# Three small moves between attention and the experts: order of work on GpSimd, a store cut into blocks, padding rows stored by the plain queue

## What was changed

Three things are changed. GpSimd does its 32 additions of x1 first, and the wait for the router's weights and their split come behind them, still in the output stage. The one store of x1 to `out`, issued at the start of the router stage, becomes eight stores of four tiles, issued by SyncE in the output stage between its loads; for that the loop over the loads is written out. The blank rows are stored by SyncE with plain DMAs, whose row it reads from `pad_row`, where GpSimd used to issue indirect DMAs after its scatters.

```diff
@@ stage_output
+            def store_rows(j):
+                sp.wait_ge(x1_ready, X1_0 + OB * (j + 1))
+                sp.dma_start(out[0:NTOK, :].rearrange("(n p) d -> p n d", p=P)[:, OB * j:OB * (j + 1), :],
+                             rows_sb[:, :].rearrange("p (n d) -> p n d", d=PAY)[:, OB * j:OB * (j + 1), 0:D]
+                             ).then_inc(x1_stored, 16)
...
-            with sp.Fori(1, NTILE // OB) as i:
+            for i in range(1, NTILE // OB):
                 for u in range(OB):
                     load(i * OB + u, u, lambda k: True)
+                if i >= 2:
+                    store_rows(i - 2)
+            store_rows(NTILE // OB - 2)
+            store_rows(NTILE // OB - 1)
             sp.wait_ge(rw_in, 160)
             sp.wait_ge(blank_ready, 2)
...
             pool.memset(rw2[:, :, :], 0.0).then_inc(rw2_zeroed, 1)
-            pool.wait_ge(rw_in, 160)
-            pool.tensor_copy(rw1_hi[:, :], rw1[:, :]).then_inc(rw1_split, 1)
-            pool.wait_ge(rw1_split, 1)
-            pool.tensor_tensor(rw1_lo[:, :], rw1[:, :], rw1_hi[:, :].bitcast(F32), ALU.subtract)
             pool.wait_ge(x_back, 16)
             with pool.Fori(0, NTILE) as n:
                 pool.wait_ge(gated_ready, n + (GATED_0 + 1))
                 x1 = rows_sb[:, ds(n * PAY, D)]
                 pool.tensor_tensor(x1, x1, gated[:, :], ALU.add).then_inc(x1_ready, 1)
+            pool.wait_ge(rw_in, 160)
+            pool.tensor_copy(rw1_hi[:, :], rw1[:, :]).then_inc(rw1_split, 1)
+            pool.wait_ge(rw1_split, 1)
+            pool.tensor_tensor(rw1_lo[:, :], rw1[:, :], rw1_hi[:, :].bitcast(F32), ALU.subtract)
@@ stage_router
         def _(sp):
-            sp.dma_start(out[0:NTOK, :].rearrange("(n p) d -> p n d", p=P),
-                         rows_sb[:, :].rearrange("p (n d) -> p n d", d=PAY)[:, :, 0:D]).then_inc(x1_stored, 16)
-
             w2v = w2[:, :].rearrange("p (e c n) -> p e c n", e=E, c=HID // P)
             for e in range(E):
                 sp.dma_start(w2v[:, e], a["w2"][e].rearrange("(c p) n -> p c n", p=P)).then_inc(w2_in, 16)
+
+            sp.wait_ge(pads_ready, 1)
+            for e in range(E):
+                row = sp.value_load(pad_row[0:1, e:e + 1], min_val=0, max_val=VOID)
+                sp.dma_start(dram["x_rows"][ds(row, P), :], blank[:, :]).then_inc(pads_stored, 16)
+            sp.wait_ge(pads_stored, 16 * E)
...
-            act.wait_ge(x1_stored, 16)
+            act.wait_ge(x1_stored, 16 * (NTILE // 4))
...
-            pool.wait_ge(pads_ready, 1)
-            for e in range(E):
-                pool.indirect_dma_start(dram["x_rows"], bass.IndirectOffsetOnAxis(ap=pad_row[:, e:e + 1], axis=0),
-                                        blank[:, :], None).then_inc(scattered, 16)
-            pool.wait_ge(scattered, 16 * (NTILE * TOPK + E))
+            pool.wait_ge(scattered, 16 * NTILE * TOPK)
```

More of the change, by code:

```diff
@@ L140, in build @@
         with ExitStack() as c2:
+            x1_stored = c2.enter_context(nc.semaphore("x1_stored"))
             rw1 = sb(c2, "rw1", [P, KC * HID])
@@ L154, in build @@
             stage_output(nc, a, dram, modrow, ident, rows_sb, stats2, rstd2, token_f, blank, out,
-                         rw1, router_weights, pad_base, tile_first, x_back)
+                         rw1, router_weights, pad_base, tile_first, x_back, x1_stored)
             stage_router(nc, a, dram, modrow, ident, rows_sb, stats2, rstd2, token_f, blank, w2, w2_in, out,
-                         router_weights, pad_base, tile_first, tile_expert, expert_f, tile_row, pad_row)
+                         router_weights, pad_base, tile_first, tile_expert, expert_f, tile_row, pad_row, x1_stored)
         stage_experts(nc, a, dram, modrow, ident, tile_expert, expert_f, tile_row, w2, w2_in,
@@ L812, in stage_output @@
 def stage_output(nc, a, dram, modrow, ident, rows_sb, stats2, rstd2, token_f, blank, out, rw1, router_weights,
-                 pad_base, tile_first, x_back):
+                 pad_base, tile_first, x_back, x1_stored):
     with ExitStack() as ctx:
@@ L987, in stage_router @@
 def stage_router(nc, a, dram, modrow, ident, rows_sb, stats2, rstd2, token_f, blank, w2, w2_in, out,
-                 router_weights, pad_base, tile_first, tile_expert, expert_f, tile_row, pad_row):
+                 router_weights, pad_base, tile_first, tile_expert, expert_f, tile_row, pad_row, x1_stored):
     with ExitStack() as ctx:
@@ L1030, in stage_router @@
         waited = sem("r_waited")
-        scattered, sums_mm, chain, pads_ready = (
-            sem("scattered"), sem("sums_mm"), sem("dispatch_chain"), sem("pads_ready"))
-        x1_stored, h2_kept = sem("x1_stored"), sem("h2_kept")
+        scattered, sums_mm, chain, pads_ready, pads_stored = (
+            sem("scattered"), sem("sums_mm"), sem("dispatch_chain"), sem("pads_ready"), sem("pads_stored"))
+        h2_kept = sem("h2_kept")
         ln_step, h2_ready, tr_mm, h2_t_step, hid_mm, act_ready, log_mm, log_ready, lgt_mm = (
```

## The computation

```python
x = x + ga * attn_ref(layernorm(x) * (1 + ca) + sa, ...)     # this sum is x1
h = layernorm(x) * (1 + cb) + sb
# router of ffn_ref
logits = silu(h @ rw1 + rb1) @ rw2 + rb2
k_logits, k_index = top_k(logits, 2);  k_prob = softmax(k_logits)
# experts: a token counts only for its two
for e in range(8):
    we = sum(where(k_index == e, k_prob, 0))
    out += we * (silu(h @ w1[e] + b1[e]) @ w2[e] + b2[e])
x = x + gb * out
```

## Baseline

| what | value |
|---|---|
| median time | 2136.32 us |
| the profiled execution's own time | 2131.18 us |
| its span in the profile | 2129.3 us |
| TensorE busy | 1857.6 us, 87% of the span |
| GpSimd busy | 357.8 us, 17% |
| first instruction of the output stage | near 1326 us |
| first instruction of the router stage | 1402.46 us |
| last of GpSimd's indirect DMAs in the router stage ends | 1576.75 us |
| first instruction of the expert stage | 1584.88 us |

### Its profile

How to read it: one execution, slowest core, us unless ns; L and a number is a source line. 1 busy time by engine, 2 the same in 40 slices (tenths; PEclk the granted TensorE clock), 3 DMA queues, 4 the chain that set the end, 5 groups by cost and what they waited for, 6 DMA issues and landing times. The chain is left out here.

```text
span 2129.3 us, 37498 instructions
## 1 busy us (share of the span) xinstructions
PE 1857.6 (87%) x10466; PEld 1188.4 (56%) x10467; DVE 1214.2 (57%) x2548; ACT 1283.8 (60%) x1387; POOL 357.8 (17%) x383
## 2 busy tenths in 40 slices
PE   2988199899898999999979998869809999999997
PEld 1433054444444444444434443758709999999997
DVE  5544167677676777777757776667512332332332
ACT  4332089899898998989979998124303223223222
POOL 1321200000100000000000000413541222222222
PEclk7989589999999999999989999889959999999999
DMA  3455680603406033150530600571236666666663
GB/s 125 144 172 183 170 182 18 131 10 76 81 16 136 5 86 71 34 118 5 102 55 21 131 11 22 155 237 61 74 138 191 188 177 180 189 175 178 189 176 86
DMA packets 156588, 239.43 MB, mean 112 GB/s; under 512 B 17697, under 2 KB 90273, under 8 KB 156385
## 3 DMA queue, kind: packets, MB, share of 16 engines
q1 hardware_dynamic: 142400, 218.50, 38.1%
q0 software_dynamic: 13824, 19.03, 4.5%
q10 hardware_dynamic: 288, 1.08, 0.2%
HBM read 173.53 MB, written 65.03 MB: 112 GB/s over the span
## 5 line engine op out<-in xcount | busy, mean ns | idle before, releaser
L771 DVE SCALAR_TENSOR_TENSOR probs<-probs,scal,bil_ps 128x512 f32<-128x512 f32 (+1 forms) x1152 | 773.6, 715 | 278.3 <-ACT probs L734 183.3
L734 ACT ACTIVATE probs<-raw_ps 128x2048 f32<-128x2048 f32 (+1 forms) x288 | 518.8, 1801 | 83.5 <-PE raw_ps L669 83.5
L741 ACT ACTIVATE probs<-probs 128x2048 f32<-128x2048 f32 (+1 forms) x288 | 529.8, 1839 | 34.9 <-DVE probs L771 34.8
L681 PE MATMUL bil_ps<-u_mv,w_st 128*128 128x512 f32 (+3 forms) x1280 | 469.9, 426 | 54.3 <-DVE probs L771 31.1
L681 PEld LDWEIGHTS bil_ps<-u_mv,w_st 128*128 128x128 f32 x1280 | 217.1, 192 | 411.3 <-DVE probs L771 380.1
L1429 ACT ACTIVATE hid_t<-fc_ps,b 128x128 f32<-128x128 f32 x576 | 156.7, 383 | 414.8 <-PE fc_ps L1396 235.9
L669 PE MATMUL raw_ps<-q_mv,k_st 128*128 128x512 f32 (+3 forms) x1280 | 335.9, 389 | 50.9 <-DMA v_sb<-v_rows 43.1
L696 PE MATMUL o_ps<-probs,v_sb 128*32 128x512 f32 (+3 forms) x2560 | 299.7, 550 | 0.4 <-POOL probs L654 0.4
L669 PEld LDWEIGHTS raw_ps<-q_mv,k_st 128*128 128x128 f32 x1280 | 211.1, 193 | 142.4 <-ACT probs L734 69.8
L1396 PE MATMUL fc_ps<-rows_t,w 128*128 128x128 f32 x2304 | 271.5, 276 | 0.0
L1396 PEld LDWEIGHTS fc_ps<-rows_t,w 128*128 128x128 f32 x2304 | 265.5, 193 | 0.1
(11 more groups left out here) (183 smaller groups left out, 1196.4 us busy)
## 6 DMA issues: line engine op xcount, KB each, us to landing
w<-in_w SPq DMA_DIRECT2D x80, 1024.0 KB, 6.1
q_mv<-q_split SPq DMA_DIRECT2D x128, 128.0 KB
rows<-x_rows SPq DMA_DIRECT2D x72, 130.0 KB, 2.3
v_rows<-v_st SPq DMA_DIRECT2D x8, 1024.0 KB, 5.0
k_st<-k_split SPq DMA_DIRECT2D x64, 128.0 KB
k_st<-k_split SPq DMA_DIRECT2D x128, 64.0 KB
v_sb<-v_rows SPq DMA_DIRECT2D x32, 256.0 KB
o_t<-o_sb SPq DMA_DIRECT2D x32, 256.0 KB, 2.2
```

The lines of the kernel that those rows point to most:

```text
L681: mm = pe.matmul(bil_ps[:, hd % 2, column:column + width], w_st[:, kt * P:(kt + 1) * P], u_mv[:, hd, qb * BLK + query:qb * BLK + query + w ...
L734: act.activation(probs[:, s % NBUF, :, first:BLK], raw_ps[:, :, first:BLK], ACT.Tanh).then_inc(tanh_ready, 1)
L741: act.activation(scores, scores, ACT.Exp).then_inc(exp_ready, 1)
L771: dve.scalar_tensor_tensor(scores, scores, scal[:, ALPHA:ALPHA + 1], bil_ps[:, hd % 2, first:BLK], ALU.mult, ALU.add).then_inc(sum_ready, 1)
```

## Measured

The edit hardly moved the run time (-0.43%).

The changed kernel takes 2125.76 us (median of 20 runs, 2113.83 to 2136.72), the kernel before 2136.09 us (median of 20 runs, 2125.44 to 2150.71): 10.3 us less. The ratio of the times is 0.9957, with a 95% interval of 0.994 to 0.9973.

A forecast was written before the change was run, and what follows sets the result against it. One thing at a time ends a stage: GpSimd at the output stage's start, its indirect-DMA queue at the router stage's end. 2136.3 - 10.1 (padding) - 5.5 (additions) + 2.7 (split) = 2123.4 us, range 2116 to 2130 us.

The forecast's parts named there:

- The padding: End of the router stage: eight blank tiles no longer issued by GpSimd, minus 10.1 us, all on the path.
- the plain stores run while GpSimd still scatters: End of the router stage: SyncE's blank-row stores overlap GpSimd's scatters, leaving the tail from last issue to expert stage unchanged.
- The additions without the wait for the split: Start of the output stage: additions no longer wait for the split, minus 5.5 us, estimated from VectorE's 9.60 us wait.
- its two reasons: Start of the output stage: TensorE's low clock and the loads would pace the first tiles, so not all 9.60 us returns.
- The split at the end: End of the output stage: GpSimd's 6.4 us split would end 2.7 us behind VectorE, SyncE about there too; plus 2.7 us.
- ScalarE's wait of 15.3 us for the one large store: Start of the router stage: the wait goes away, but VectorE's normalising paced the first blocks, so counted as nothing.
- The rival: Output stage: SyncE's waits or 4 MB of stores delay loads, 16 us over eight blocks, giving 2140 us; no separate chance.

## Review

### Why the prediction was nearly right, and which of its steps were off

The forecast was 2123.4 us, 12.7 us faster; measured were 2125.76 us, 10.3 us faster between medians, ratio 0.9957 (0.994 to 0.9973). The main cause of the gain is the padding that GpSimd no longer issues behind its scatters: from the last block's places to the expert stage it took 38.24 us on average in four traces with GpSimd's padding (37.96 to 38.51) and 29.99 us in three with SyncE's (29.21 to 30.91), 8.3 us less. The second part is the output stage: 76.28 us on average in four traces with the split ahead of the additions, 73.64 us in three with GpSimd's split behind them, 2.6 us less. Together 10.9 us, and the medians show 10.3. The moves by themselves gave 5.4 us (padding), 4.2 us (additions first) and 0.45 us (stores by blocks) between medians of 10 and 26 runs. Their sum, 10.0 us, agrees, but more closely than such medians can show: the ratio of the padding alone is not clear of 1 (0.9978, 0.9946 to 1.0011), and that of the additions alone allows for 3 to 15 us (0.9956, 0.9928 to 0.9984). So the shares of the two moves rest on the stages in the traces. The terms of the forecast add up to 12.9 us, 2.0 us more than the stages show: 1.8 us too much for the padding, 0.4 us too little for the additions, 0.6 us too little for the price of the split.

- **The padding, forecast as minus 10.1 us: the right place, and 1.8 us too much.** What GpSimd no longer issues was priced rightly: from the last places to the end of its last issue it took 30.2 us on average with its padding and 20.1 us in the three traces with SyncE's, 10.1 us less. The step that failed is that the plain stores run while GpSimd still scatters, so that the time from the last issue to the expert stage stays as it was: it went from 8.1 us to 9.9 us on average (8.56, 9.77 and 11.34), 1.8 us more. In the changed kernel SyncE's stores of blank rows came 4.9 to 6.3 us apart while GpSimd scattered, and the last four within 3.5 us once it had finished; the last was issued 6.5 us behind GpSimd's last, and the expert stage began 2.1 us after it. So a new wait stood in the place of the old. With the padding alone in the kernel, two of the gaps were 6.4 and 8.4 us, the last store was 9.4 us behind, and the experts began 11.34 us after GpSimd's last issue, against 8.03 to 8.13 us with GpSimd's padding. With half of the stores issued by ScalarE, the experts began 7.30 us after GpSimd's last issue and 26.58 us after the last places, 2.6 us sooner than in the changed kernel. Why the stores come slowly beside the scatters is open: no run took apart SyncE's reading of the row and the store itself.
- **The additions without the wait for the split, forecast as minus 5.5 us: right.** The last addition ended 65.7 us after the start of the stage on average in four traces (63.98 to 66.92), against 71.65 us in four with the split first (70.54 to 72.40): 5.9 us. That it was less than VectorE's 9.60 us of waiting is what the forecast said, and of its two reasons the loads are seen: after, the next thing in line is a wait of 4.79 us for the fifth load. TensorE's low clock holds less well: its granted clock from 1340 to 1350 us was 0.51 before, when it stood much of the time, and 0.83 after. The 5.5 us were an estimate without a sum, so that it came within 0.4 us is in part luck.
- **The split at the end, forecast as plus 2.7 us: the size near, the mechanism wrong.** The forecast let GpSimd's split, and SyncE's last stores beside it, finish behind VectorE. Instead the split stopped VectorE: one small `tensor_scalar`, 0.18 us before, took 3.70 us and ended 0.05 us behind GpSimd's subtraction, and the square root, the reciprocal and the last product came behind it. From the last addition to the router stage it took 4.5 to 5.0 us with the split first, 8.03 us in all three kernels with GpSimd's split last, and 4.78 us with the split taken off GpSimd, its subtraction left out, and all of SyncE's stores kept: 3.3 us given back, which is the price. The forecast's size came near because the stage waits for the split in both accounts; what it left out is the 0.92 us that VectorE's and ScalarE's last three instructions take behind it. Without the split on GpSimd the kernel took 2117.66 us (median of 5). The Trainium skill has this in "SBUF — State Buffer", section "Who interferes with whom": VectorE's second pair of SBUF ports is also GpSimd's only one, and an instruction such as `tensor_scalar`, which can take a mode that uses both pairs, stands until GpSimd's instruction is over, if GpSimd's came first. The trace agrees: GpSimd's subtraction began 0.84 us ahead, and the instruction took 3.70 us instead of 0.18. The 32 `bn_aggr` right before it, 2.22 us in both kernels, were not held beside GpSimd.
- **ScalarE's wait of 15.3 us for the one large store, forecast as worth nothing: right.** With the store cut into blocks alone, the kernel took 2137.01 us against 2137.46. VectorE's normalising was what TensorE waited for, with the ScalarE wait and without it: TensorE's first instruction came 5.25 us after the start of the router stage in the kernel before, in the changed one and with the store by blocks alone.
- **The rival, loads of attention's output delayed by the stores for 16 us: it didn't happen.** With stores by blocks alone the output stage took 76.41 us, against 76.75 and 76.91.

The forecast priced both moves from one trace, whose router stage was the shortest of all: 143.4 us to the last places, where a second trace of the same kernel had 155.1 us. It did no harm, since no term was taken from that stretch. But whoever compares the first two traces finds the router stage 6.0 us longer after (149.4 against 143.4) and a gain of 3.1 us in all, and could blame the change for it. The second trace of the unchanged kernel speaks against that.

### What to carry to other kernels

A late instruction on an idle engine isn't free when it lands beside the chain that ends a stage: long work of GpSimd on SBUF belongs where VectorE has nothing short and urgent to do. ScalarE is worth a try: its two copies took 1.90 us each beside VectorE's work, but the subtraction was not tried there. When the last work of a queue is moved to another queue, price it there at the pace it has beside the old one (here 4.9 to 8.4 us a store instead of the 1.26 us that GpSimd took), and spread it over two queues if it becomes the last. Where single runs differ by more than the gain, read each stage in several traces, a second one of the unchanged kernel among them, before a longer stage is put down to the change.

### What the runs showed of the hardware that was not expected

- A VectorE `tensor_scalar` of 32 numbers a partition took 3.69 to 3.70 us beside a GpSimd subtraction of 4.49 to 4.50 us, in all three kernels that had it there, and 0.18 us otherwise.
- While GpSimd issues a row of indirect DMAs, signals to other engines can arrive late. In the second trace of the kernel before, ScalarE began the router's last block 5.13 us after TensorE's last product for it, in the first trace 0.10 us after, and its wait there was 8.63 us instead of 3.60. VectorE's small instructions behind the last places took 14.0 to 24.4 us instead of 7.7 us in seven of eight traces. From the start of the router stage the first block's places came after 59.6 to 61.0 us in all eight traces, and GpSimd's first scatter about 1 us later; the last block's came after 143.4 us in the one trace in which the lateness is nearly absent, and 6 to 18 us later in the others. So the lateness gathers while GpSimd scatters. That the indirect DMAs cause it is still a guess, for no run took them away, and the trace with little lateness has them too. Part of the loss is TensorE's clock: the granted clock was 0.50 for 6 us after TensorE had stood 3.15 us, and 1.00 in the same step of the first trace. SyncE's slow padding stores fall into the same stretch, and may be the same thing.
